# A reordered opening, and the row maxima of two heads side by side in row groups of TensorE

## The chip, the cores and the metric

The kernel runs on the 8 cores of one Trainium2 chip. Each core works alone on two of the sixteen batches and holds all the weights. The metric is the device time of the slowest core in microseconds, the median over the runs shown.

## The reference, cut to what matters

```python
# x: (16, 512, 128); 16 heads of 8 channels; 8 experts of 256, two taken per token
q, k, v = x @ Wq.T + bq, x @ Wk.T + bk, x @ Wv.T + bv          # split into heads
scores = einsum('bqhd,bkhd->bhqk', q, k) * attn_scale[0]       # + a mask (causal within the reordered chunks)
attn = softmax(scores, axis=-1)
x = layernorm(x + (attn @ v) @ Wo.T + bo)
mask, share = top-2 of softmax(x @ Wg), shares scaled to sum 1
h = relu(einsum('ebsd,edh->ebsh', x * mask, W1) + b1)
x = layernorm(x + sum over experts of share * (h @ W2 + b2))
```

## The kernel before

All of it is fp32. A product whose operands must keep their precision runs in the type `F32R` on values split into a high and a low part. A head has 8 channels. Queries and keys are stacked as `SPLIT` = 3 parts of 8 rows, so that one product over 24 rows gives the whole score. A head takes `ROWS` = 32 partitions, a group of `GH` = 4 heads takes 128; there are `NG` = 4 groups for each of 2 batches, 8 in all.

`q_base[:, n, :]` holds the stacked queries of a whole group. `k_head[:, h, :]` holds the keys of one head in its 32 rows and zeros in the others, so that a product over all 128 rows of `q_base` and `k_head[:, h]` picks one head. `high[:, KEYS[n % 2], :]` holds the stacked keys of a whole group. Rows 24 and 25 of a head in `k_head` are ones. They pick up the negated row maximum, which `max_rows` puts into `q_full` through TensorE and `put_rows` on ScalarE.

The scores are computed twice. First TensorE makes them with the queries as the stationary operand (`max_unit`, L733). VectorE adds the mask and reduces each row to its maximum (L1143). Then TensorE makes them with the keys as the stationary operand (`score_unit`, L763). ScalarE takes the exponential (`exp_unit`, L1001), POOL masks the diagonal, and TensorE multiplies by the values (`values`, L778). Both passes cut a head in three units, of 512, 384 + 128 and 256 columns. The order is written out by hand: slots from -13 to the end, one score unit in each of slots 0 to 95. The maxima run 13 to 15 slots ahead of the scores (`max_units`), and `plan()` places all other stages in slots. Each engine goes through the slots in order and waits on semaphores, so a stage that waits holds back all behind it on that engine. Group g's scores begin in slot 12 g. Maxima use three banks of PSUM in turn (SM0, SM1, H), scores three (Y, ST0, ST1).

Opening: SP loads the weights `wqk`, `xT`, `packed` (biases and small constants). ScalarE issues four small DMAs of biases, zeroes eight tiles of `k_head` (L939), scales the query weights (L944). TensorE projects queries and keys of groups 0 and 1 of batch 0 (`project_qk`, L697). ScalarE takes the high parts (`high_qk`, L962), VectorE or POOL the stack (`stack_qk`, L1132 and L609). The keys of groups 0 and 1 are copied into `k_head` by SP's DMAs (`place_keys`) and by ScalarE (L1082). For all other groups the projection runs once more in a compact form (`own`, `project_own`, `split_own`). Its parts are written to the tensor `stacks` in memory (`write_stack`, L497) and read back in the stacked layout (`read_stack`, L510 and L520). On SP's queue follow the loads of the expert weights, `load_w2` and `load_w1` in slot 6 (L474 to L479). ScalarE splits them in eight pieces, `split_high` in slots 24, 29, 34 and so on (L1007), the first four from `w2`.

Of the kernel before, what the change touches and what calls it, by code (L numbers as in the profile page):

```python
# [5 lines left out]
P = 128  # L6
ALU = mybir.AluOpType
ACT = mybir.ActivationFunctionType
AX = mybir.AxisListType
# [76 lines left out]
WARM_UPS = 4  # L86
# [8 lines left out]
def plan():  # L95
# [10 lines left out]
    for gg in range(B * NG):  # L106
# [5 lines left out]
        if gg >= NG:  # L112
            put(first - UNITS * HEADS + UNITS * GH + 1, "read_stack", gg)
# [12 lines left out]
    put(7, "bias_through")  # L126
    put(56, "project_v", 1)
# [68 lines left out]
def moe_attention_kernel(nc, xT_in, x_in, wqk_in, wvo_in, packed_in, w1_in, w2_in, out):  # L196
    PLAN, SLOT_END = plan()
    with ExitStack() as ctx:
# [89 lines left out]

        packed_loaded = sem("packed_loaded")
        wqk_loaded = [sem(f"wqk_loaded{g}") for g in range(NG)]  # L290
# [6 lines left out]
        queries_in = [sem(f"queries_in{g}") for g in range(NG)]  # L297
        one_rows_set = sem("one_rows_set")
# [20 lines left out]
        bias_set = sem("bias_set")  # L319
        wg_set = sem("wg_set")  # L320
# [139 lines left out]
        stacks = nc.dram_tensor("stacks", (B, 2, NG * GH, SPLIT, D, T), F32, kind="Internal").ap()  # L460
# [4 lines left out]
        def _(sp):  # L465
            sp.dma_start(wqk[:, 0], wqk_in[0]).then_inc(wqk_loaded[0], 16)
            sp.dma_start(xT[:, 0, :], xT_in[0]).then_inc(xT_loaded[0], 16)
            sp.dma_start(packed[:, :], packed_in).then_inc(packed_loaded, 16)
            for g in range(1, NG):
                sp.dma_start(wqk[:, g], wqk_in[g]).then_inc(wqk_loaded[g], 16)  # L470
            sp.dma_start(wvo[:, :, :], wvo_in).then_inc(wvo_loaded, 16)
# [20 lines left out]
            def write_stack(b, w):  # L492

                for s in sorted(range(SPLIT), key=lambda s: s == 2 - w):
# [4 lines left out]
            def read_stack(n):  # L499

                b, g = divmod(n, NG)
                sp.wait_ge(stack_out[2 * b + 1], 16 * SPLIT)
                if not b:

                    sp.wait_ge(keys_zeroed[g], ZERO_STEPS[g])
                else:

                    sp.wait_ge(st_done, UNITS * (HEADS * (b - 1) + GH * (g + 1)))
                for j in range(GH):
                    sp.dma_start(k_head[ROWS * j:ROWS * j + SPLIT * D, GH * g + j, :].bitcast(F32),  # L510
                                 stacks[b, 1, GH * g + j].rearrange("s d t -> (s d) t")).then_inc(keys_in[GH * g + j], 16)
# [7 lines left out]
                for j in range(GH):  # L519
                    sp.dma_start(q_base[ROWS * j:ROWS * j + SPLIT * D, n % 3, :].bitcast(F32),  # L520
                                 stacks[b, 0, GH * g + j].rearrange("s d t -> (s d) t")).then_inc(queries_in[g], 16)
# [25 lines left out]
            for n in range(STACKED_GROUPS, NG):  # L547
                read_stack(n)
            stages = {"load_w2": load_w2, "load_w1": load_w1, "write_stack": write_stack, "read_stack": read_stack,
# [6 lines left out]
        def _(pool):  # L556
# [29 lines left out]
            pool.wait_ge(wq_scaled_done, NG)  # L586
            for w in range(2):
# [24 lines left out]
            def split_own(b, w):  # L612
# [3 lines left out]
                if b:  # L616

                    pool.wait_ge(stack_out[w], 16 * SPLIT)
# [59 lines left out]
        def _(pe):  # L678
# [42 lines left out]
            def max_unit(n):  # L721
                b, g, j, u = unit_of(n)
                h = GH * g + j
                if j == 0 and u == 0:
                    if NG * b + g < STACKED_GROUPS:
# [3 lines left out]
                if u == 0:  # L729
                    pe.wait_ge(keys_in[h], 16 * (b + 1))  # L730
                take(max_bank(n)[0], (smax_done, n + 1))
                for i, at in MAX_UNITS[u]:
                    mm = nc.tensor.matmul(max_bank(n)[1][:, at:at + P * (i + 1)],  # L733
# [615 lines left out]
```

## Time and profile before

| | |
|---|---|
| median of 3 runs | 199.07 us (197.75 to 199.35) |
| the profiled execution | 197.0 us |
| its span, slowest core (core 2) | 195.3 us |
| spans of the 8 cores | 190.5, 193.5, 195.3, 188.5, 193.7, 189.7, 194.8, 192.5 us |
| TensorE, VectorE, ScalarE, POOL busy | 163.6, 135.2, 119.8, 85.7 us |
| first `wqk` DMA: issue, to landing | 0.81, 2.5 us |
| `w2` DMA on core 0, to landing | 9.7 us |

Times inside the execution count from the span's start on core 2 where no other core is named. Busy time of TensorE counts matmuls that overlap each other, so a high share is not an engine at its peak. PEclk is the granted clock as a share of 2.4 GHz. A wait for several semaphores is put down to the one that came last by the profile.

### The profile page before, as it was taken

To read this page: it belongs to the slowest core of one execution; us is meant where nothing else is said; L and a number is where in the kernel's file an instruction comes from. 1 tells how busy PE (TensorE), PEld (TensorE's weight loads), DVE (VectorE), ACT (ScalarE), POOL (GpSimd) and SP (SyncE) were. 2 spreads that over 40 slices of the span, in tenths; PEclk is the share of its full clock that TensorE was granted. 3 is DMA by queue.
4 is the path that set the end of the run, shared out by engine and by line. 5 is a ranking of instruction groups with operands and counts; after the bars stand their busy time and mean duration, and the time that the engine had idled before them with its cause. 6 is when DMAs were issued, how large, how long until landed. Compare 5 with 4: busy or idle time off the path is not lost.

```text
span 195.3 us, 3292 instructions; the slowest of 8 cores (188.5 to 195.3 us)
## 1 busy us (share of the span) xinstructions
PE 163.6 (84%) x1019; PEld 110.3 (56%) x1019; DVE 135.2 (69%) x448; ACT 119.8 (61%) x231; POOL 85.7 (44%) x123
## 2 busy tenths in 40 slices
PE   4479979998989999899797998879599957999760
PEld 2258867556565656656555464447366733788430
DVE  4437988868777777775983420998976319899952
ACT  1988269647686676836457684817555609479611
POOL 7424508413746783631235221635705406355412
PEclk9999999999999999999999999999969997599998
DMA  4701773889812020000000006800000096001001
GB/s 84 189 13 33 226 201 84 253 230 315 217 35 76 0 81 3 0 0 0 3 2 0 5 3 124 305 0 3 0 0 0 3 174 257 3 0 54 2 0 54
DMA packets 8545, 14.81 MB, mean 76 GB/s; under 512 B 1536, under 2 KB 2816, under 8 KB 8272
## 3 DMA queue, kind: packets, MB, share of 16 engines
q1 hardware_dynamic: 8384, 14.61, 26.9%
q8 instruction: 8, 0.13, 0.3%
q14 instruction: 9, 0.07, 0.1%
q10 hardware_dynamic: 144, 0.00, 0.0%
HBM read 10.51 MB, written 3.70 MB: 73 GB/s over the span
## 4 chain that ended last, share of the span: by engine, by line
PE 50%; DVE 15%; issue 11%; ACT 9%; DMA 7%; POOL 4%; ACTq 2%; POOLq 1%; DVEq 0%
PE ps L778 9%; PE ps L763 9%; PE ps L733 7%; DMA sbc<-shares 6%; PE ps L862 5%; PE ps L880 4%; DVE hs L1258 4%; DVE ps L1143 3%; PE ps L697 3%; ACT k_head L939 2%; ACT q_full L991 2%; DVE k_head L1251 2%; PE ps L745 2%; ACTq L935 2%; PE ps L708 2%
## 5 line engine op out<-in xcount | busy, mean ns | idle before, releaser
L1143 DVE CUSTOM_DVE_ANT_0 ps<-ps,neg 128x512 f32<-128x512 f32 (+3 forms) x128 | 60.2, 514 | 18.1 <-PE ps L733 17.6
L1001 ACT ACTIVATE probs<-ps 128x512 f32<-128x512 f32 (+1 forms) x96 | 47.6, 530 | 21.5 <-PE ps L763 21.0
L600 POOL TENSOR_SCALAR_AFFINE_SELECT probs<-probs 128x128 f32<-128x128 f32 x64 | 24.6, 406 | 47.4 <-ACT probs L1001 47.4
L763 PE MATMUL ps<-q_full,k_head 128*128 128x512 f32 (+3 forms) x128 | 39.6, 358 | 3.2 <-ACT q_full L991 3.2
L661 POOL TENSOR_TENSOR k_head<-hs,k_head 128x512 fp32r<-128x512 f32 x19 | 27.7, 1467 | 31.9 <-ACT k_head L1052 31.9
L1258 DVE TENSOR_TENSOR hs<-hs,sbc 128x512 f32<-128x512 f32 x32 | 28.6, 925 | 15.3 <-DMA sbc<-shares 15.2
L733 PE MATMUL ps<-k_head,q_base 128*128 128x512 f32 (+3 forms) x128 | 37.5, 336 | 0.0
L763 PEld LDWEIGHTS ps<-q_full,k_head 128*128 128x128 f32 x128 | 22.7, 188 | 18.6 <-ACT probs L1001 9.9
L880 PE MATMUL ps<-k_head,w2h 128*128 128x512 f32 x64 | 26.5, 422 | 2.3 <-DVE k_head L1251 1.0
L1042 ACT ACTIVATE hs<-ps,packed 128x512 f32<-128x512 f32 x32 | 21.8, 686 | 9.9 <-PE ps L862 9.9
L1052 ACT ACTIVATE k_head<-hs 128x512 fp32r<-128x512 f32 x32 | 19.8, 626 | 13.0 <-DVE hs L1258 12.8
L778 PE MATMUL ps<-probs,v_aug 128*32 128x256 f32 (+2 forms) x384 | 26.4, 355 | 0.9 <-POOL probs L600 0.7
L733 PEld LDWEIGHTS ps<-k_head,q_base 128*128 128x128 f32 x128 | 22.4, 193 | 1.8 <-DVE q_base L1132 0.7
L1143 DVE DVE_READ_ACCUMULATOR2_ANT smax<- 128x1 f32 x128 | 17.9, 140 | 0.0
L880 PEld LDWEIGHTS ps<-k_head,w2h 128*128 128x128 f32 x64 | 12.7, 198 | 9.1 <-ACT k_head L1052 3.5
L862 PE MATMUL ps<-y1h,w1h 128*128 128x512 f32 x32 | 13.8, 430 | 3.3 <-ACT hs L1042 3.3
L778 PEld LDWEIGHTS ps<-probs,v_aug 128*32 128x32 f32 x384 | 8.0, 108 | 11.1 <-issue 5.5
L862 PE MATMUL ps<-y1h,w1l 128*128 128x512 f32 x32 | 13.3, 414 | 0.0
L862 PE MATMUL ps<-y1l,w1h 128*128 128x512 f32 x32 | 13.1, 409 | 0.0
L880 PE MATMUL ps<-k_head,w2l 128*128 128x512 f32 x32 | 13.1, 409 | 0.0
L1251 DVE TENSOR_TENSOR k_head<-hs,k_head 128x512 fp32r<-128x512 f32 x13 | 12.0, 921 | 0.1
L697 PE MATMUL ps<-xT,wqk 128*128 128x256 f32 x16 | 7.5, 623 | 5.1 <-ACT wqk L944 3.2
(128 smaller groups left out, 206.7 us busy)
## 6 DMA issues: line engine op xcount, KB each, us to landing
sbc<-shares SPq DMA_DIRECT2D x16, 256.0 KB, 6.5
stacks<-y1h SPq DMA_DIRECT2D x8, 256.0 KB, 3.3
sbc<-w_in SPq DMA_DIRECT2D x2, 1024.0 KB, 10.7
k_head<-stacks SPq DMA_DIRECT2D x24, 48.0 KB
q_base<-stacks SPq DMA_DIRECT2D x24, 48.0 KB
stacks<-y1l SPq DMA_DIRECT2D x4, 256.0 KB, 3.6
wqk<-wqk_in SPq DMA_DIRECT2D x4, 128.0 KB, 4.8
xT<-xT_in SPq DMA_DIRECT2D x2, 256.0 KB, 4.4
```

The lines of the kernel that those rows point to most:

```text
L600: G.affine_select(out=v, in_=v, compare_op=ALU.is_ge, fill=0.0, base=0, pattern=pattern, channel_multiplier=-1).then_inc(causal, 1)
L661: G.tensor_tensor(hs_l[:, U % HB, :], hs[:, U % SB, :], hs_h[:, U % HB, :].bitcast(F32), ALU.subtract).then_inc(hs_l_done, 1)
L733: mm = nc.tensor.matmul(max_bank(n)[1][:, at:at + P * (i + 1)], q_base[:, (NG * b + g) % 3, P * i:P * i + P], k_head[:, h, 0:P * (i + 1)], ...
L763: mm = nc.tensor.matmul(score_bank(n)[:, at:at + T - P * i], k_head[:, GH * g + j, P * i:P * i + P], q_full[:, (NG * b + g) % 2, P * i:T], ...
L778: mm = nc.tensor.matmul(PV[32 * j:32 * j + 32, q:end], v_aug[:, i, head_of(g, j), :], probs[:, n % 2, j, at:at + end - q], start=(piece == ...
L862: mm = nc.tensor.matmul(hidden_bank(U)[1], w[:, at:at + P], y[:, b, :], start=(k == 0), stop=(k == 2))
L880: mm = nc.tensor.matmul(y_bank(b)[1], w[:, C * u:C * u + C], h[:, U % HB, :], start=False, stop=(k == 2 and u == HU - 1))
L1001: A(probs[:, gg % 2, j, at:at + width], score_bank(n)[:, 0:width], ACT.Exp).then_inc(exp_done, 1)
L1042: A(hs[:, U % SB, :], hidden_bank(U)[1], ACT.Relu, bias=b1).then_inc(relu_done, 1)
L1052: A(hs_h[:, U % HB, :], hs[:, U % SB, :], ACT.Identity).then_inc(hs_h_done, 1)
L1143: ins = V.tensor_tensor_reduce(scores, scores, neg[:, T - P * (i + 1):T], 1.0, MASKED, ALU.add, ALU.max, smax[:, GH * g + j, i:i + 1])
L1258: V.tensor_tensor(hs[:, U % SB, :], hs[:, U % SB, :], sbc[:, u // 2, :], ALU.mult).then_inc(hs_done, 1)
```

## The change

Opening. The columns of `packed` that the opening needs (biases, scale) come as a DMA of their own, second on SP's queue; the rest comes later. The four bias gathers move from ScalarE's queue to SP's, behind the last `wqk`. ScalarE zeroes the tiles of group 2 before it scales the weights, and those of group 3 after `split_own(0, ...)`. It computes the biases and their low parts, which VectorE did. `own_bias` is computed by POOL ahead of `own` and not by VectorE. The gate weights are split in slot 40. TensorE runs 8 warm-up products and not 4.

Maxima. They no longer read `k_head` but the whole-group rows in `high`, at the 24 rows of the head. The units of two heads are issued together, in even units only, at rows 0 and 32 or 64 and 96. There are four banks for them (Y is new), and two for the scores, so score n waits for exponential n-2 and not n-3. For groups 2 to 7 the whole-group rows are read back from `stacks` by one more DMA (256 KB a group, `read_stack`), for which each batch's keys are written with a fourth part. The read into `k_head` becomes a stage of its own (`read_keys`), which the scores wait for and not the maxima; `read_stack` of batch 1 moves from slot 12 g - 35 to slot 12 g - 27.

```diff
-WARM_UPS = 4
+WARM_UPS = 8
...
-            put(first - UNITS * HEADS + UNITS * GH + 1, "read_stack", gg)
+            put(first - UNITS * HEADS + UNITS * GH + 1, "read_keys", gg)
+            put(first - 27, "read_stack", gg)
...
+    put(40, "gate_weights")
...
-            return (("SM0", SM[0]), ("SM1", SM[1]), ("H", H))[n % 3]
+            return (("SM0", SM[0]), ("SM1", SM[1]), ("H", H), ("Y", Y))[n % 4]
+        def max_of(n):
+            gg, v = divmod(n, UNITS * GH)
+            pair, u = divmod(v // 2, UNITS)
+            return gg, 2 * pair + v % 2, u
...
-            return (Y, ST[0], ST[1])[n % 3]
+            return ST[n % 2]
...
             sp.dma_start(wqk[:, 0], wqk_in[0]).then_inc(wqk_loaded[0], 16)
+            sp.dma_start(packed[:, 0:BV], packed_in[:, 0:BV]).then_inc(columns_loaded, 16)
             sp.dma_start(xT[:, 0, :], xT_in[0]).then_inc(xT_loaded[0], 16)
-            sp.dma_start(packed[:, :], packed_in).then_inc(packed_loaded, 16)
             for g in range(1, NG):
                 sp.dma_start(wqk[:, g], wqk_in[g]).then_inc(wqk_loaded[g], 16)
+            for g in range(NG):
+                sp.dma_start(bias_in[GH * D * g:GH * D * (g + 1), :], ...).then_inc(own_bias_loaded, 16)
+            sp.dma_start(packed[:, BV:PACKED], packed_in[:, BV:PACKED]).then_inc(packed_loaded, 16)
...
-                for s in sorted(range(SPLIT), key=lambda s: s == 2 - w):
+                for s in sorted(range(SPLIT + w), key=lambda s: s == 2 - w):
...
             def read_stack(n):
                 b, g = divmod(n, NG)
+                sp.wait_ge(stack_out[2 * b + 1], 16 * (SPLIT + 1))
+                if n - 2 < STACKED_GROUPS:
+                    for j in range(GH):
+                        sp.wait_ge(keys_in[GH * (n - 2) + j], 16)
+                sp.wait_ge(sm_done, UNITS * GH * (n - 1))
+                sp.dma_start(high[:, KEYS[n % 2], :].bitcast(F32),
+                             stacks[b, 1, GH * g:GH * g + GH].rearrange("h s d t -> (h s d) t")).then_inc(key_rows_in[n % 2], 16)
...
-            for n in range(STACKED_GROUPS, NG):
-                read_stack(n)
+            read_stack(2)
+            read_keys(2)
+            read_keys(3)
+            read_stack(3)
...
+            pool.wait_ge(own_bias_loaded, 16 * NG)
+            pool.wait_ge(group_of_set, 1)
+            own_in = bias_in.rearrange("p (w g) -> p w g", w=2)
+            link(G.tensor_tensor(own_in, own_in, group_of[:, :].unsqueeze(1).broadcast_to([P, 2, NG]), ALU.mult))
+            link(G.tensor_tensor(own_in[:, :, 0:2], own_in[:, :, 0:2], own_in[:, :, 2:4], ALU.add))
+            link(G.tensor_tensor(own_bias[:, :], own_in[:, :, 0], own_in[:, :, 1], ALU.add))
+            G.tensor_tensor(own_bias[:, 0:1], own_bias[:, 0:1], packed[:, SCALE:SCALE + 1], ALU.mult).then_inc(own_bias_set, 1)
...
             def max_unit(n):
+                if n % 2:
+                    return
+                gg, _, u = max_of(n)
...
+                for m in (n, n + 1):
+                    take(max_bank(m)[0], (smax_done, m + 1))
+                for part, (i, at) in enumerate(MAX_UNITS[u]):
+                    for m in (n, n + 1):
+                        r = slice(ROWS * max_of(m)[1], ROWS * max_of(m)[1] + SPLIT * D)
+                        mm = nc.tensor.matmul(max_bank(m)[1][:, at:at + P * (i + 1)],
+                                              q_base[r, gg % 3, P * i:P * i + P],
+                                              high[r, KEYS[gg % 2], 0:P * (i + 1)], ...)
...
-                if n >= 3:
-                    pe.wait_ge(exp_done, n - 2)
+                if u == 0:
+                    pe.wait_ge(keys_in[GH * g + j], 16 * (b + 1))
+                if n >= 2:
+                    pe.wait_ge(exp_done, n - 1)
...
             act.wait_ge(one_rows_set, 1)
-            for h in range(STACKED_GROUPS * GH, HEADS):
-                A(tiles(k_head[:, h, :]), ...).then_inc(keys_zeroed[h // GH], 1)
+            zero_keys(2)
+            act.wait_ge(columns_loaded, 16)
+            scale_queries(0)
+            A(bias[:, 1, :], packed[:, BK:BK + NG], ACT.Identity)
+            A(bias[:, 0, :], packed[:, BQ:BQ + NG], ACT.Identity, scale=packed[:, SCALE:SCALE + 1]).then_inc(bias_scaled, 1)
+            act.wait_ge(bias_scaled, 1)
+            for w in range(2):
+                A(bias_lo[:, w, :], bias[:, w, :], ACT.Identity, scale=packed[:, LO_Q + w:LO_Q + w + 1]).then_inc(bias_set, 1)
+            act.wait_ge(bias_set, 2)
+            for g in range(1, NG):
+                scale_queries(g)
...
             for w in (1, 0):
                 split_own(0, w)
+            zero_keys(3)
```

## Rows read from the trace of the kernel before

**Rows 1.** The chain that ended last: start us, us, what.
```profile
4.06 1.28 ACT L939
...
10.80 3.75 PE ps L697 x8
...
25.62 0.47 PE ps L763
...
133.44 0.70 PE ps L880 x3
```

**Rows 2.** Timeline of the opening: start us, us, engine, line, operation, output and input, count.
```profile
1.53 2.08 PE L907 MATMUL ps<-k_head 128*128 128x512 f32 x4 [1.53 <-DVE k_head L1103]
...
5.36 5.00 ACT L939 ACTIVATE k_head<-ident,one_rows 128x512 fp32r<-128x512 f32 x8
...
10.27 1.26 ACT L944 ACTIVATE wqk<-wqk,packed 128x128 f32<-128x128 f32 x4
...
11.44 0.76 ACT L962 ACTIVATE high<-ps,bias_lo,packed 128x512 fp32r<-128x512 f32 x1
```

**Rows 3.** Timeline, from the first maximum to the first negation.
```profile
14.50 0.80 PE L733 MATMUL ps<-k_head,q_base 128*128 128x512 f32 x1
...
15.33 0.70 DVE L1143 CUSTOM_DVE_ANT_0 ps<-ps,neg 128x512 f32<-128x512 f32 x1 [0.89 <-PE ps L733]
...
16.29 1.28 POOL L609 TENSOR_TENSOR high<-hs,high 128x512 fp32r<-128x512 f32 x1 [3.14 <-ACT high L962]
...
23.49 0.18 DVE L1158 TENSOR_SCALAR nmax<-smax 128x16 fp32r<-128x16 f32 x1
```

**Rows 4.** Stretches: us; busy of PE, PEld, DVE, ACT, POOL (count); PEclk, DMA, GB/s.
```profile
46.70:57.60 10.90, 10.31 (x85) 6.38 (x85) 8.39 (x35) 7.81 (x17) 6.77 (x11) 1.00 0.60 175
```

**Rows 5.** Timeline of slot 3 of a group: maximum, then values.
```profile
49.08 0.40 PE L733 MATMUL ps<-k_head,q_base 128*128 128x512 f32 x1
...
49.41 0.64 PE L778 MATMUL ps<-probs,v_aug 128*32 128x256 f32 x8
```

**Rows 6.** Timeline of SP's queue, and ScalarE's first split of `w2`.
```profile
20.04 1.23 SPq L497 DMA_DIRECT2D stacks<-y1h  x2
...
24.43 2.10 SPq L510 DMA_DIRECT2D k_head<-stacks  x4
27.28 2.74 SPq L520 DMA_DIRECT2D q_base<-stacks  x4
30.12 1.53 SPq L510 DMA_DIRECT2D k_head<-stacks  x4
...
37.56 0.98 SPq L474 DMA_DIRECT2D sbc<-w_in  x1
...
47.74 0.62 ACT L1007 ACTIVATE w2h<-sbc 128x512 fp32r<-128x512 f32 x1
```

**Rows 7.** The tile `w_in`, core 2, 37 to 38.6 us: the `w2` load.
```profile
DMA to landing us min/median/max: 9.4/9.4/9.4
```

**Rows 8.** Line L1007 on core 0, 40 to 60 us: idle before it, us and times.
```profile
  DMA sbc<-w_in: 0.2, 1
```

**Rows 9.** Groups by shape: the smallest ScalarE operation: busy us, mean ns, idle.
```profile
L1030 ACT ACTIVATE el<-lsub 128x32 f32<-128x32 f32 x2 | 0.5, 230 | 0.7 <-DVE lsub L1217 0.7
```

**Rows 10.** The tile `wqk`, 3.2 to 4.2 us: the last two of its loads.
```profile
L470 SPq DMA_DIRECT2D wqk<-wqk_in x2: 608/667/726, 2.8 to 3.6; - x2
...
DMA to landing us min/median/max: 5.0/5.1/5.3
```

**Rows 11.** The tile `w_in`, core 5, 37 to 38.6 us: the `w2` load.
```profile
DMA to landing us min/median/max: 8.3/8.3/8.3
```

**Rows 12.** Timeline of TensorE after two idle times (the idle time in brackets).
```profile
141.45 0.63 PE L827 MATMUL ps<-ident,o_tok 128*128 128x128 f32 x4 [2.43 <-issue]
...
162.38 0.51 PE L862 MATMUL ps<-y1h,w1h 128*128 128x512 f32 x1 [3.32 <-ACT hs L1042]
```

**Rows 13.** Stretches after these idle times, columns as in the fourth group.
```profile
141.00:147.00 6.00, 5.55 (x20) 3.72 (x21) 4.04 (x8) 2.91 (x5) 0.42 (x1) 0.72 0.00 0
163.00:169.00 6.00, 6.00 (x13) 3.05 (x12) 6.00 (x6) 3.79 (x8) 3.72 (x3) 0.51 0.23 84
```

More of the change, by code:

```diff
@@ L297, in moe_attention_kernel @@
         queries_in = [sem(f"queries_in{g}") for g in range(NG)]
+        key_rows_in = [sem(f"key_rows_in{n}") for n in range(2)]
         one_rows_set = sem("one_rows_set")
@@ L520, in read_stack, with read_keys @@
                     sp.dma_start(q_base[ROWS * j:ROWS * j + SPLIT * D, n % 3, :].bitcast(F32),
-                                 stacks[b, 0, GH * g + j].rearrange("s d t -> (s d) t")).then_inc(queries_in[g], 16)
+                                 stacks[b, 0, GH * g + j, 0:SPLIT].rearrange("s d t -> (s d) t")).then_inc(queries_in[g], 16)
+            def read_keys(n):
+                b, g = divmod(n, NG)
+                sp.wait_ge(stack_out[2 * b + 1], 16 * (SPLIT + 1))
+                if not b:
+                    sp.wait_ge(keys_zeroed[g], ZERO_STEPS[g])
+                else:
+                    sp.wait_ge(st_done, UNITS * (HEADS * (b - 1) + GH * (g + 1)))
+                for j in range(GH):
+                    sp.dma_start(k_head[ROWS * j:ROWS * j + SPLIT * D, GH * g + j, :].bitcast(F32),
+                                 stacks[b, 1, GH * g + j, 0:SPLIT].rearrange("s d t -> (s d) t")).then_inc(keys_in[GH * g + j], 16)
             def spread(b):
@@ L721, in max_unit @@
             def max_unit(n):
[L722 to L725, printed above, removed]
+                if n % 2:
+                    return
+                gg, _, u = max_of(n)
+                b, g = divmod(gg, NG)
+                if n % (UNITS * GH) == 0:
+                    if gg < STACKED_GROUPS:
+                        pe.wait_ge(*stacked(2 * g))
                         pe.wait_ge(*stacked(2 * g + 1))
@@ L753, in score_unit @@
                 if n == 0:
-                    for m in (0, 2, 3):
+                    for m in (2, 3):
                         pe.wait_ge(*stacked(m))
@@ L925, in _ @@
                 elif slot < 0:
-                    keep_warm(Y)
+                    pe.wait_ge(*stacked(2))
+                    keep_warm(ST[0])
                 run(stages, slot)
@@ L931, in _, with zero_keys, scale_queries @@
             A = nc.scalar.activation
-            for g in range(NG):
-                act.dma_start(bias_in[GH * D * g:GH * D * (g + 1), :],
-                              packed_in.rearrange("(j r) c -> j r c", r=ROWS)[:, 0:D, BQ:BQ + 2 * NG]).then_inc(own_bias_loaded, 16)
-            act.wait_ge(one_rows_set, 1)
-            for h in range(STACKED_GROUPS * GH, HEADS):
-                A(tiles(k_head[:, h, :]), ident[:, :].unsqueeze(1).broadcast_to([P, NT, P]),
-                  ACT.Identity, bias=one_rows[:, h % GH:h % GH + 1], scale=0.0).then_inc(keys_zeroed[h // GH], 1)
-            act.wait_ge(packed_loaded, 16)
-            for g in range(NG):
+            def zero_keys(g):
+                for j in range(GH):
+                    A(tiles(k_head[:, GH * g + j, :]), ident[:, :].unsqueeze(1).broadcast_to([P, NT, P]),
+                      ACT.Identity, bias=one_rows[:, j:j + 1], scale=0.0).then_inc(keys_zeroed[g], 1)
+            def scale_queries(g):
                 act.wait_ge(wqk_loaded[g], 16)
@@ L1110, in _, with gate_weights @@
                 V.memset(iota[:, e:e + 1], float(e))
[L1111 to L1125 removed]
+            V.tensor_copy(ident_r[:, :], ident[:, :]).then_inc(ident_r_set, 1)
+            dve.wait_ge(bias_set, 2)
+            def gate_weights():
+                dve.wait_ge(packed_loaded, 16)
+                wg = packed[:, WG:WG + E]
+                link(V.tensor_copy(wg_r[:, 0, :], wg))
+                V.tensor_tensor(wg_r[:, 1, :], wg, wg_r[:, 0, :].bitcast(F32), ALU.subtract).then_inc(wg_set, 1)
             def stack_qk(n):
```

62 lines of the change are left out of this document (22 added, 40 removed).

## The prediction

> **What bounds the kernel now.** I read the list of cores first. The profiled core is the slowest, and the cores differ by up to 7 us although they run the same program (the table above). The profiled run took 197.0 us against this core's span of 195.3, so 1.7 us lie outside the span. It is 2.1 us under the median of the runs shown, 199.07, so I work out differences on the trace and add them to 199.07.
>
> Next the chain of waits over the opening. ScalarE issues four small DMAs, loads its table, zeroes eight key tiles, and only then scales the weights that TensorE waits for [rows 1, 2]. The first maximum starts at 14.50 [rows 3], the first score at 25.62 [rows 1]. In between VectorE is the bound: its 12 reductions of group 0 run from 15.33 to the negation at 23.49 [rows 3].
>
> Then the timeline of a steady group, 46.7 to 57.6. TensorE is busy for 10.31 of 10.9 us, VectorE for 8.39, ScalarE for 7.81 [rows 4]. In slots 2 to 7 TensorE goes from score to maximum to values without a wait that matters. At the end of the group the order is last maximum, negation, `max_rows`, `q_full`, next score; in between score, maximum and values follow each other as in [rows 5].
>
> Last the queue of SyncE, which nothing in the chain names. It issues without a gap from 27.28 until `w2` at 37.56 [rows 6]. `w2` lands 9.4 us later, at 46.96 [rows 7], and ScalarE's first split of it (`split_high`, slot 24) starts at 47.74 [rows 6]. ScalarE runs in order, so that slack is 0.8 us. On core 0 it is already gone: the split waited 0.2 us for the DMA [rows 8].
>
> **The opening, step by step.** ScalarE loses its DMA issues (0.81 to 4.06), so the table load of 1.28 can end near 2.1. Four of the eight zeroings stay, at 5.00/8 = 0.625 each: 4.6. The new column load is second on SP, behind `wqk[0]`, which lands 2.5 after its issue at 0.81 (the table above), so 3.3. The columns should be there by 4.6. Scaling group 0 takes 0.31 (1.26/4 apart), to 4.9. The two bias and two low-bias operations come from VectorE. The nearest small ScalarE row is 230 ns [rows 9], and each pair waits for a semaphore: 1.2 together, 6.1. Then three more scalings, the last of which needs `wqk[3]`. Today that is issued at 3.6 and lands 5.3 later, at 8.9 [rows 10]; with packed rows, `wvo` and the second `xT` behind it, it can land as early as 3.6 + 2.5 = 6.1. I take 7.2, so `high_qk(0)` starts at 7.5 (bounds 6.4 to 9.2) against 11.44 [rows 2].
>
> TensorE does not delay this. Eight warm-ups at 2.08/4 = 0.52 last from 1.53 to 5.7, about when `xT` lands (now 5.57, with one DMA more ahead of it and 146 KB less). Each projection half took 0.94 (3.75 for four). Even so, with `xT` at 5.7, keys are done by 7.6 and queries by 9.5. If the warm-ups bring the later pace, half of it, queries are done by 7.6 [rows 1].
>
> From `high_qk(0)` to the first maximum: the second `high_qk` 0.65 later, its 0.79, VectorE's 0.75 and 0.06 of handoff, 2.25 in all. Before it was 3.06, as TensorE was late. First maximum 9.75, first reduction 10.4. The 12 reductions need 1.82 per head at full rate (0.67 + 0.52 + 0.25 + 0.38 from start to start), 7.3 instead of the 8.1 measured. Negation 0.4, then 1.73 to the score as now [rows 1, 3]: **first score at 19.9, 5.7 earlier**.
>
> What was moved is covered until then. `zero_keys(3)`, 2.5 us, now lies behind ScalarE's split at about 15.3 and ends at 17.8, before `put_rows` at 19.1; without that 1.3 of cover it would delay the score by what it overruns. The four bias gathers (0.63 each) move to SP behind `wqk[3]`, 4.2 to 6.7, and push `wvo` and the second `xT` back by that and the packed rest. Neither is used before slot -2. Their four operations on POOL cost 1.2 ahead of `own`: own weights near 11, and TensorE comes to them at 10.8. It may wait there 0 to 1 us while VectorE has four units queued, so I charge nothing. `gate_weights` in slot 40 is two operations of 0.16 in VectorE's idle time.
>
> **SP's queue decides what is kept.** Group 1's keys are ready 5.6 after `high_qk(0)`, at 13.1 instead of 17.57 (16.29 + 1.28, [rows 3]), so 4.5 earlier. SP then issues four copies and seven writes instead of six (+0.6, as two took 1.23 [rows 6]). Hence the query rows of group 2 are read at 23.3 instead of 27.28, only 4.0 earlier. Behind that come `read_keys(2)` (2.10 at 24.43, which before was issued in the shadow of the write it waited for), the whole-group row read of group 3 (0.5) and one more write for batch 1 (0.6). So `w2` is issued at 37.56 - 4.0 + 3.2 = **36.8** and lands at 46.2. Slot 24, which wants it, would come at 47.74 - 5.7 = 42.0. ScalarE stands for about 4 us and everything behind it with it. At slot 24 the gain of 5.7 is cut to 47.74 - 46.2 = **1.5 us**. Bounds: SP at its shortest issues (0.38 each, as in the keys of group 3 [rows 6], instead of 0.5) and the shortest landing of the eight cores, 8.3 [rows 11], give 42.9 and a gain of 4.8; a landing of 9.7 (core 0) and `wqk[3]` as late as now give 48.2 and nothing.
>
> What is late next: TensorE gets through slots 24 to 26 and then waits for the exponential of slot 25, idle from about 43.3 to 47.4. Where TensorE stood 2.43 us, until 141.45, its clock fell from 2.4 to 1.2 GHz a little after it went on, granted 0.72 from 141 to 147, so 6 x 0.28 = 1.7 us not granted. After 3.32 us idle at 162.38 it was 0.51 from 163 to 169, 2.9 us [rows 12, 13]. Range 0 to 2.9; I take half of 1.7, **+0.8**, as ScalarE and POOL have caught up but set some of these slots. The Trainium skill ("TensorE: Matmul & The Clock Gate", "Why this matters for your kernels") asks that TensorE have no gaps of more than about 3 us; the rows of this core show a fall after less.
>
> **The pairs.** Two heads use row groups 0 and 32, or 64 and 96, of both operands, with two banks at once. The 1280 columns of a head cost 0.53 us at 0.213 per 512 (three follow each other in 0.70 [rows 1]), so if both run side by side a group saves 4 x 0.53 / 2 = 1.1. Against it stands a change of the array's shape ahead of and behind each of six pairs. No row shows this shape. The nearest is values after a maximum: the maximum begins at 49.08, streams 0.21, values begin at 49.41 [rows 5]. So 0.12 of drain and about 0.11 of unhidden weight load, 0.23 per change, six times 1.4. In slots 2 to 7, where values run too, the maxima of half a group less their second run save 0.53 (2560 columns become 1280) and three pairs put one more change of shape each and an unhidden load in the way, 3 x 0.23 = 0.7: +0.2. The last maximum now goes in slot 7 and not 8, which brings the negation some 0.3 forward, but `max_rows` stands in slot 10 behind slot 9's pair, which takes that back. I take +0.1 per group for four groups, **+0.4**; bounds per group -0.6 (the whole tail is won) to +0.8 (no overlap). The Trainium skill ("TensorEngine Tiling (Array Packing)", "Key Properties") says that changing the tiling mode drains TensorE; the gap before values agrees, and it speaks against short pairs.
>
> Score banks fall from three to two: score n waits for exponential n-2. In slots 2 to 7 that is long done. In slots 0, 1, 9 and 10, where three scores follow closely, it costs 0.1, which the tail hides. VectorE's fourth bank costs nothing.
>
> **Sum.** -1.5 + 0.8 + 0.4 = -0.3, so 198.8 us from 199.07 (on this trace 196.7 from 197.0).
>
> **The rivals.**
> A, the gain is kept: SP's issues get short in a quieter queue, `w2` lands at 43 to 44.5, TensorE stands under 2 us and keeps its clock, and the tail of each group is won. -4 - 0.2 x 4 = -4.8: about 194.3. For it: the key reads of group 3 took 0.38 each [rows 6]. Against: a write takes 0.6 wherever it stands. Chance 0.33.
> B, slower: the pairs don't overlap, so the saving is gone and the changes of shape stay. 0.8 x 6 groups + 0.8 - 1.5 = +4.1: 203.2. It decides from 0.4 us per group on. Chance 0.16. The Trainium skill ("TensorE: Matmul & The Clock Gate", "Part 3") has small row tiles running together; were it so here without exposed loads, slots 2 to 7 would save about 0.5 and rival A gets likelier.
> C, slower by the clock alone: the long wait costs the 2.9 seen after 162.38 and `w2` lands late, -0.4 + 2.9 + 0.4 = +2.9: 202.0. It decides if TensorE stands over 4 us. Chance 0.08.
> D, mine: the opening is faster and `w2` takes it. Chance 0.43.
>
> **How the numbers follow.** D spans 197 to 201 by its bounds (-1.5 to +1.5 around the sum). The range reaches into A down to 194.5 and into B and C up to 202.8, leaving out some 2 in 10. Faster by over 1% (below 197.1, about what a measurement tells from no change) is A and a little of D: 0.36. Slower by over 1% (above 201.1) is B, C less their mild ends: 0.24. Within 1%: 0.40.
>
> **What would show it.** `high_qk(0)` near 7.5 and the first score near 20. On ScalarE's first split of `w2`, an idle time of 2 to 4 us with the DMA `w_in` as releaser, and SP's issue near 36.8. TensorE's granted clock below 1.0 near 48. Groups after that of 11.0 to 11.2 us, pairs whose two matmuls start together. If `w2` is issued before 35, or the split shows no wait, the prediction is wrong and A holds. If groups take 11.5 or more, it is B.

## The result, and the profile after

| | before | after |
|---|---|---|
| median, range (4 runs each, same chip) | 198.93 us (197.75 to 199.35) | 230.58 us (228.15 to 233.34) |
| ratio, 95% interval | | 1.160 (1.148 to 1.173) |
| the profiled execution, span of its slowest core | 197.0, 195.3 us | 233.3, 231.6 us (core 6) |
| spans of the 8 cores | 188.5 to 195.3 us | 213.1 to 231.6 us |
| granted clock, mean of a core | 0.964 to 0.993 | 0.724 (core 6) to 0.811 (core 3) |

The changed kernel is 31.7 us slower. The forecast was 198.8 us, and no rival came near. Some executions, the profiled one after and all with 32 rows or with added products among them, ran with one half of the chip's cores slowed by some per cent, and the loss does not come from that, as the two undisturbed ones after took 230.23 and 230.93 us. The busy time, the granted clock and the chain (shares of the waits and work that ended last) of the profile's page show where to look (after, core 6):

```profile
PE 211.1 (91%) x1023; PEld 126.7 (55%) x1023; DVE 133.2 (58%) x441; ACT 122.9 (53%) x235; POOL 86.2 (37%) x127
PEclk9955555555555555555555589999999799999998
PE 65%; issue 9%; DVE 9%; ACT 4%; DMA 4%; POOL 3%; POOLq 0%; ACTq 0%; DVEq 0%
```

VectorE, ScalarE and POOL were busy about as long as before (135.2, 119.8 and 85.7 us in the table above). TensorE alone went from 163.6 to 211.1, and its clock row reads 5 from about 12 to 134 us. The stretches say it in numbers (columns as in [rows 4]: the stretch, its length, busy time and count of PE, PEld, DVE, ACT and POOL, PEclk, DMA share, GB/s):

```profile
12.00:30.00 18.00, 17.12 (x53) 10.73 (x51) 9.17 (x41) 7.96 (x15) 5.06 (x4) 0.50 0.58 162
60.00:90.00 30.00, 30.00 (x148) 14.97 (x151) 14.56 (x62) 13.77 (x28) 11.59 (x19) 0.50 0.13 37
90.00:130.00 40.00, 40.00 (x199) 22.10 (x192) 17.98 (x72) 17.21 (x35) 12.37 (x21) 0.50 0.10 28
140.00:170.00 30.00, 27.23 (x225) 15.59 (x221) 16.07 (x54) 20.11 (x40) 11.87 (x20) 1.00 0.23 72
```

From 60 to 130 us TensorE is never idle, and it is granted half of its clock, 1.2 GHz, for all of it. VectorE drops to a busy share of 14.56/30 = 49%, against 8.39/10.9 = 77% in [rows 4]. So TensorE is the bound, and it is slow although it has no gap. Its timeline in a steady group answers to [rows 5]:

```profile
61.42 0.79 PE L774 MATMUL ps<-high,q_base 24*128 24x384 f32 x4
62.14 1.22 PE L808 MATMUL ps<-q_full,k_head 128*128 128x512 f32 x3
63.30 0.58 PE L774 MATMUL ps<-high,q_base 24*128 24x256 f32 x2
63.80 0.58 PE L808 MATMUL ps<-q_full,k_head 128*128 128x256 f32 x1
64.31 1.08 PE L823 MATMUL ps<-probs,v_aug 128*32 128x256 f32 x8
```

The products with the values, which the change does not touch, take 1.08 for eight where they took 0.64 [rows 5]. What the half clock costs is read from the start of `q_full` on ScalarE, one for each group of four heads. Before (core 2), and then after (core 3, the fastest core), the first three groups and the last:

```profile
24.87 0.60 ACT L991 ACTIVATE q_full<-ps 128x512 fp32r<-128x512 f32 x1 [4.02 <-PE ps L747]
35.08 0.60 ACT L991 ACTIVATE q_full<-ps 128x512 fp32r<-128x512 f32 x1 [0.67 <-PE ps L747]
46.06 0.60 ACT L991 ACTIVATE q_full<-ps 128x512 fp32r<-128x512 f32 x1 [0.81 <-PE ps L747]
...
105.32 0.60 ACT L991 ACTIVATE q_full<-ps 128x512 fp32r<-128x512 f32 x1 [0.40 <-PE ps L747]
```

```profile
19.83 0.60 ACT L1048 ACTIVATE q_full<-ps 128x512 fp32r<-128x512 f32 x1 [1.78 <-PE ps L790]
32.53 0.60 ACT L1048 ACTIVATE q_full<-ps 128x512 fp32r<-128x512 f32 x1 [0.68 <-PE ps L790]
49.99 0.60 ACT L1048 ACTIVATE q_full<-ps 128x512 fp32r<-128x512 f32 x1 [0.68 <-PE ps L790]
...
115.76 0.60 ACT L1048 ACTIVATE q_full<-ps 128x512 fp32r<-128x512 f32 x1
126.25 0.63 ACT L1048 ACTIVATE q_full<-ps 128x512 fp32r<-128x512 f32 x1
```

The opening did what it was to do: group 0 starts at 19.83, 5.0 earlier. (On cores 0, 1 and 4 it starts at 19.9 to 20.2, on 2, 5 and 7 at 21.6 to 22.0, and on core 6, whose clock has already fallen, at 26.77.) Then a group takes 17.46 us (32.53 to 49.99) against 10.98. Over all eight, core 3 loses 26.0 us from group 0 to group 7 (19.83 to 126.25, against 24.87 to 105.32), and its full clock returns near 102. Behind that the pairs go on at the full clock, and group 6 takes 10.49 (115.76 to 126.25), no more than the 10.97 of before. Core 6, at half clock from the opening on, has the last `q_full` at 146.36, 41 us later than before. Behind it the cores need 85 to 87 us to the end, and before needed 90. The whole loss lies in the stretch of the maxima and scores.

The opening of core 3, whose clock held there, beside [rows 1 to 3] (start us, us, engine, line, operation):

```profile
6.34 1.13 ACT L990 ACTIVATE wqk<-wqk,packed 128x128 f32<-128x128 f32 x3 [0.59 <-DMA wqk<-wqk_in]
7.38 1.43 ACT L1019 ACTIVATE high<-ps,bias_lo,packed 128x512 fp32r<-128x512 f32 x2
9.82 0.50 PE L774 MATMUL ps<-high,q_base 24*128 24x512 f32 x2 [1.29 <-DVE q_base L1185]
15.50 2.55 ACT L984 ACTIVATE k_head<-ident,one_rows 128x512 fp32r<-128x512 f32 x4
18.43 0.18 DVE L1212 TENSOR_SCALAR nmax<-smax 128x16 fp32r<-128x16 f32 x1
20.68 0.47 PE L808 MATMUL ps<-q_full,k_head 128*128 128x512 f32 x1 [0.88 <-ACT q_full L1048]
```

`high_qk(0)` starts at 7.38 (forecast 7.5), the first maximum at 9.82 (9.75), the first score at 20.68 (19.9). The first maximum also shows what a pair is. Two products of 512 columns end 0.50 us after the first began; at this place of the opening one alone took 0.47 (the first experiment below, core 3), and the same two over all 128 rows took 0.71, one behind the other (the third experiment, core 0):

```profile
9.43 0.71 PE L774 MATMUL ps<-high,q_base 128*128 128x512 f32 x2 [1.02 <-DVE q_base L1185]
```

So the two of a pair run side by side. The Trainium skill says so of products in different row groups ("TensorE: Matmul & The Clock Gate", "The mechanism"), and this trace agrees.

### The profile page after: what moved, and what is told of

Read it like the earlier page. It is cut to its first block, busy times and chain, and to the rows that moved or that the text cites. A ratio compares the mean times of both kernels' runs of the same rounds, so it can differ in the third digit from the quotient of the medians.

```text
span 231.6 us, 3370 instructions; the slowest of 8 cores (213.1 to 231.6 us)
## 1 busy us (share of the span) xinstructions
PE 211.1 (91%) x1023; PEld 126.7 (55%) x1023; DVE 133.2 (58%) x441; ACT 122.9 (53%) x235; POOL 86.2 (37%) x127
## 4 chain that ended last, share of the span: by engine, by line
PE 65%; issue 9%; DVE 9%; ACT 4%; DMA 4%; POOL 3%; POOLq 0%; ACTq 0%; DVEq 0%
PE ps L808 19%; PE ps L823 13%; PE ps L774 12%; DVE hs L1312 4%; PE ps L744 3%; DMA sbc<-shares 3%; PE ps L908 3%; PE ps L790 2%; PE ps L926 2%; PE ps L953 2%; DVE k_head L1305 2%; PE ps L753 1%; PE ps L788 1%; POOL k_head L697 1%; PE ps L864 1%
## 5 line engine op out<-in xcount | busy, mean ns | idle before, releaser
L1058 ACT ACTIVATE probs<-ps 128x512 f32<-128x512 f32 (+1 forms) x96 | 49.1, 525 | 56.7 <-PE ps L808 56.2
L808 PE MATMUL ps<-q_full,k_head 128*128 128x512 f32 (+3 forms) x128 | 57.4, 518 | 2.3 <-ACT probs L1058 1.2
L808 PEld LDWEIGHTS ps<-q_full,k_head 128*128 128x128 f32 x128 | 31.4, 277 | 32.4 <-issue 16.1
L823 PE MATMUL ps<-probs,v_aug 128*32 128x256 f32 (+2 forms) x384 | 37.6, 485 | 0.4 <-POOL probs L636 0.4
L1312 DVE TENSOR_TENSOR hs<-hs,sbc 128x512 f32<-128x512 f32 x32 | 29.1, 938 | 11.4 <-DMA sbc<-shares 10.9
L774 PE MATMUL ps<-high,q_base 24*128 24x512 f32 (+3 forms) x128 | 33.0, 561 | 2.1 <-DVE q_base L1185 2.1
L774 PEld LDWEIGHTS ps<-high,q_base 24*128 24x128 f32 x128 | 16.3, 280 | 17.4 <-issue 11.4
L926 PEld LDWEIGHTS ps<-k_head,w2h 128*128 128x128 f32 x64 | 12.2, 190 | 10.3 <-issue 5.0
L823 PEld LDWEIGHTS ps<-probs,v_aug 128*32 128x32 f32 x384 | 9.3, 129 | 12.8 <-issue 10.5
L655 POOL TENSOR_TENSOR y1l<-hs,y1h 128x512 fp32r<-128x512 f32 x4 | 5.1, 1274 | 18.8 <-ACT y1h L1030 16.5
L1305 DVE TENSOR_TENSOR k_head<-hs,k_head 128x512 fp32r<-128x512 f32 x13 | 10.9, 836 | 0.1
## 6 DMA issues: line engine op xcount, KB each, us to landing
sbc<-w_in SPq DMA_DIRECT2D x2, 1024.0 KB, 10.4
```

Of the source, the lines that this page charges most:

```text
L774: mm = nc.tensor.matmul(max_bank(m)[1][:, at:at + P * (i + 1)], q_base[r, gg % 3, P * i:P * i + P], high[r, KEYS[gg % 2], 0:P * (i + 1)], ...
L808: mm = nc.tensor.matmul(score_bank(n)[:, at:at + T - P * i], k_head[:, GH * g + j, P * i:P * i + P], q_full[:, (NG * b + g) % 2, P * i:T], ...
L823: mm = nc.tensor.matmul(PV[32 * j:32 * j + 32, q:end], v_aug[:, i, head_of(g, j), :], probs[:, n % 2, j, at:at + end - q], start=(piece == ...
L926: mm = nc.tensor.matmul(y_bank(b)[1], w[:, C * u:C * u + C], h[:, U % HB, :], start=False, stop=(k == 2 and u == HU - 1))
L1058: A(probs[:, gg % 2, j, at:at + width], score_bank(n)[:, 0:width], ACT.Exp).then_inc(exp_done, 1)
L1312: V.tensor_tensor(hs[:, U % SB, :], hs[:, U % SB, :], sbc[:, u // 2, :], ALU.mult).then_inc(hs_done, 1)
```

## The experiments

The theory after this reading: products that use few of the 128 rows let the clock fall and keep it down, however busy TensorE is. The rivals: the opening does it; the two score banks, the added DMAs or their waits do it; or the changes of the array's shape do it.

**The two halves alone.** The first kernel is before with the opening's hunks only (core of the edit):

```diff
-WARM_UPS = 4
+WARM_UPS = 8
+            sp.dma_start(packed[:, 0:BV], packed_in[:, 0:BV]).then_inc(columns_loaded, 16)
+            zero_keys(2)
+            scale_queries(0)
...
+            zero_keys(3)
```

> The changed opening on the kernel before, with the maxima as before (128 rows, one head at a time, three banks for maxima and three for scores). Theory 1 (the 24-row maxima let TensorE's clock fall): clock 0.95 or more through the attention; first score near 20.5 instead of 25.6. Theory 2 of my prediction (the w2 load takes the gain back): ScalarE's first split of w2 waits 2 to 4 us for that DMA, time 196.5 to 199.5. Rival (the reordered opening itself starts the fall of the clock): granted clock at 0.5 from 12 to 30 us on, time above 210.

The second is before with all the hunks of the maxima, the banks and the reads:

```diff
-                                          q_base[:, (NG * b + g) % 3, P * i:P * i + P],
-                                          k_head[:, h, 0:P * (i + 1)], start=True, stop=True, skip_group_check=True)
+                                              q_base[r, gg % 3, P * i:P * i + P],
+                                              high[r, KEYS[gg % 2], 0:P * (i + 1)], ...)
```

> The maxima side by side on the opening of before. Theory 1: the clock is at 0.5 from the first groups to about the end of the maxima, 225 to 238 us. Rival (opening is the cause): 197 to 203 us with a clock of 0.95 or more.

Measured: the opening alone 191.88 us, ratio 0.971 (0.963 to 0.978). The maxima alone 234.52 us, ratio 1.184 (1.173 to 1.196), with mean clocks of 0.776 to 0.815. By the ratios that is -5.8 and +36.5 of 198 us, whose sum of 30.7 is near the 31.7 of the whole change. So the opening keeps its full gain when it is alone, and the loss is all of the other half. Two lines of the timeline of the opening alone (core 2) answer to [rows 6]:

```profile
32.38 0.95 SPq L482 DMA_DIRECT2D sbc<-w_in  x1
...
41.92 0.62 ACT L1033 ACTIVATE w2h<-sbc 128x512 fp32r<-128x512 f32 x1
```

SP comes to `w2` 5.2 earlier, the split starts 5.8 earlier, and no idle time stands in front of it.

**Only the rows.** The changed kernel, where each maximum uses all 128 rows of the same tiles. It then sums the products of four heads. Order, banks, columns, DMAs and waits stay.

```diff
-                        r = slice(ROWS * max_of(m)[1], ROWS * max_of(m)[1] + SPLIT * D)
+                        r = slice(0, P)
```

> The changed kernel with each product of the maxima over all 128 rows of the queries and of the group's keys: it sums four heads, so the maxima are not those of one head and the output is not the reference's. Same banks, order, waits and transfers as the change; the two of a pair can no longer run at once. Theory 1: clock 0.95 or more, 195 to 201 us. Rival (score banks, order and waits of the change are the cause, the clock only follows them): 220 or more, clock under 0.85.

Measured: 196.36 us (196.21, 196.52), ratio 0.992 (0.982 to 1.001). One line, 34 us less than the changed kernel, and the clocks are back at 0.950 to 0.991. The DMAs, banks and waits are all still there, so they are not the cause. But with the few rows this edit also takes away that pairs run side by side, and the changes of shape.

**The rows without the pairs.** Before, with its opening, banks, order and tiles; only the rows of each maximum are cut to the 24 of its head, one head at a time:

```diff
+                r = slice(ROWS * j, ROWS * j + SPLIT * D)
                 for i, at in MAX_UNITS[u]:
                     mm = nc.tensor.matmul(max_bank(n)[1][:, at:at + P * (i + 1)],
-                                          q_base[:, (NG * b + g) % 3, P * i:P * i + P],
-                                          k_head[:, h, 0:P * (i + 1)], start=True, stop=True, skip_group_check=True)
+                                          q_base[r, (NG * b + g) % 3, P * i:P * i + P],
+                                          k_head[r, h, 0:P * (i + 1)], start=True, stop=True, skip_group_check=True)
```

> The kernel before with one edit: each maximum over the head's own 24 rows instead of all 128, still one head at a time and in the same order. Theory 1 (few rows, not pairs): clock near 0.5 in the attention, 225 to 245 us. Rival (it is the pairing: two at once, or the change of the array's shape): the shape changes as often as in the pairs or more, but no two run at once; if only simultaneous running lowers the clock, it stays over 0.95 and the time is 199 to 205 us.

Measured: 287.77 us (285.37, 290.18) against 198.37, far above the 245 that was expected at most. The same products over fewer rows cost some 45%. No pair, no new bank and no new DMA is in it. The same stretch of core 6, then of core 1, and the timeline of TensorE on core 6 show that the recorded clock can't be read alone:

```profile
60.00:90.00 30.00, 30.00 (x113) 14.43 (x113) 12.29 (x46) 9.77 (x20) 5.89 (x13) 1.00 0.25 74
```

```profile
60.00:90.00 30.00, 30.00 (x125) 14.71 (x121) 11.02 (x42) 9.80 (x19) 7.55 (x13) 0.50 0.05 14
```

```profile
60.13 0.80 PE L764 MATMUL ps<-q_full,k_head 128*128 128x512 f32 x1
60.85 0.79 PE L734 MATMUL ps<-k_head,q_base 24*128 24x512 f32 x1
61.58 0.69 PE L764 MATMUL ps<-q_full,k_head 128*128 128x384 f32 x1
```

Core 6 is recorded at 1.00 and core 1 at 0.50, yet both get through the same small number of products (113 and 125 in 30 us), and a score of 512 columns takes 0.80 on core 6, where the trace of before has 0.47 [rows 1]. The durations are those of the half clock. The mean clocks of the cores (0.991, 0.680, 0.995, 0.977, ...) don't go with their spans (all 275.5 to 288.5 us).

**Full rows given back.** The changed kernel with one more product ahead of each pair, over all 128 rows and 512 columns, into a bank that the pair then overwrites:

```diff
+                nc.tensor.matmul(max_bank(n)[1][:, 0:T], q_base[:, gg % 3, 0:P], high[:, KEYS[gg % 2], 0:T],
+                                 start=True, stop=True, skip_group_check=True)
```

> The changed kernel with one more product per pair, over all 128 rows and 512 columns, into the bank that the pair then overwrites: 48 more products, 0.21 us each at full clock. Theory 1 (what keeps the clock is enough work over all rows): the clock comes back to 0.93 or more in the attention and the time is 196 to 206 us, in spite of more work. Rival (each change of the array's shape, or the narrow product as such, lowers the clock): the clock stays near 0.5 there and the time is 235 to 250 us.

Measured: 206.23 us (203.69 to 208.14). There are 48 pairs. In the trace of before, products of 512 columns that follow each other at the full clock start 0.23 us apart (core 2, 133.51, 133.75 and 133.98), so this adds about 48 x 0.23 = 11 us of work to TensorE, and the kernel runs 24 us faster. Pairs, shape changes, banks and reads are as in the changed kernel. Two stretches of core 7:

```profile
30.00:60.00 30.00, 29.41 (x211) 16.45 (x210) 21.09 (x88) 19.41 (x40) 14.61 (x27) 0.99 0.71 206
60.00:90.00 30.00, 29.58 (x224) 16.66 (x222) 20.75 (x88) 20.32 (x43) 16.44 (x28) 1.00 0.20 56
```

224 products in 30 us instead of 148, at 1.00. What it is over the kernel with all rows, 206.23 - 196.36 = 9.9, is near the 11 of the added products. The changes of shape fall as a cause, and the clock stands.

**How many rows.** The changed kernel with 32 rows, and before with 64 rows per maximum:

```diff
-                        r = slice(ROWS * max_of(m)[1], ROWS * max_of(m)[1] + SPLIT * D)
+                        r = slice(ROWS * max_of(m)[1], ROWS * max_of(m)[1] + ROWS)
```

> The changed kernel with the maxima over the head's whole row group of 32 rows and not its 24 (the 8 more are zeros on the query side). Theory 1: nearly the same few rows, so 226 to 234 us, clock 0.75 to 0.80. Rival (a row group not filled is what costs): clock above 0.93, under 203 us.

```diff
+                r = slice(2 * ROWS * (j // 2), 2 * ROWS * (j // 2) + 2 * ROWS)
```

> The kernel before with each maximum over the 64 rows that hold the head and its neighbour (zeros there), one head at a time. Theory 1, if the rows count in proportion: between 24 rows (288 us) and 128 rows (198 us); clock mixed between cores, 205 to 275 us. Rival (any product that does not fill the array is as bad as 24 rows): 280 us or more.

Measured: 225.82 us (223.66, 227.98), as expected but for 0.2, and 279.03 us (277.82 to 283.15), between the two ranges that were expected. That the loss would shrink in proportion to the rows was wrong: 64 rows cost 80 us, 24 rows 89. The clock is kept or lost, there is little between. It is not lost at one place either. Core 5 of the kernel with 64 rows held it for 30 us longer than its core 2:

```profile
30.00:60.00 30.00, 29.59 (x150) 16.56 (x149) 20.23 (x79) 17.93 (x36) 10.58 (x21) 0.94 0.61 183
60.00:90.00 30.00, 30.00 (x126) 13.92 (x125) 11.79 (x44) 10.77 (x21) 8.81 (x14) 0.50 0.06 14
```

While the clock held there, the first two groups took 12.46 and 13.31 us, against 10.20 and 10.97 on core 5 of before. So few rows one head at a time have a second, smaller price, some 2.3 us a group at the full clock. What it consists of was not traced; the changes of the array's shape are one candidate.

**What the opening's gain is made of.** The opening alone, with four warm-ups as before:

```diff
-WARM_UPS = 8
+WARM_UPS = 4
```

> The changed opening alone, with 4 warm-up products as before instead of 8. If the gain of 6 us comes from ScalarE's earlier start, it stays but for the slower pace of the projections: 192 to 194.5 us, first maximum 0.5 to 2 us later. Rival (the longer warm-up is most of it): 196 us or more.

Measured: 194.40 us, ratio 0.978 (0.966 to 0.990), against 0.971 with eight. Most of the gain is ScalarE's earlier start. The warm-ups' share, some 1.5 us, is inside the intervals, but the traces show it: the first maximum starts at 10.3 to 11.6 us over the eight cores, where with eight warm-ups it starts at 9.4 to 9.8 on seven of them.

**The `w2` step, with the clock kept.** The prediction's own step can be tested on the kernel with all rows. There core 3 shows it at its largest; what ScalarE's split of `w2` (L1064) waited for between 38 and 55 us, then the stretches around it:

```profile
its engine sat idle before it (us, times) until:
  DMA sbc<-w_in: 3.3, 1
```

```profile
42.00:46.00 4.00, 3.88 (x29) 3.01 (x28) 3.63 (x15) 2.86 (x6) 1.54 (x4) 1.00 0.85 222
46.00:50.00 4.00, 0.47 (x9) 0.14 (x1) 0.55 (x4) 1.37 (x3) 0.00 (x0) 0.83 1.03 305
50.00:54.00 4.00, 4.00 (x22) 1.63 (x22) 1.41 (x4) 1.22 (x3) 2.01 (x3) 0.50 0.90 299
54.00:58.00 4.00, 4.00 (x27) 2.04 (x23) 1.63 (x8) 1.50 (x3) 2.95 (x4) 0.50 0.41 109
```

The split waits 3.3 us, TensorE stands for 3.5 of the 4 us from 46 to 50, and its clock falls to 0.50 behind it, as forecast. Group 2 of this core takes 19.40 us (`q_full` at 43.57 and 62.97). On core 0 the wait is 0.2, and yet group 2 takes 13.58 there. TensorE stands for the whole-group row read of group 4, which was issued at 41.01 and landed 11.6 us later, beside the loads of `w2` and `w1`:

```profile
52.72 0.70 PE L774 MATMUL ps<-high,q_base 128*128 128x512 f32 x2 [1.97 <-DMA high<-stacks]
```

The next kernel issues `load_w2` right behind `read_keys(2)`, ahead of the reads of group 3:

```diff
-    put(6, "load_w2")
...
             read_keys(2)
+            load_w2()
             read_keys(3)
```

> The kernel with maxima over all 128 rows (its output is not the reference's, as there), and the load of w2 issued right after read_keys(2), some 9 us earlier. There the split of w2 waited 0.2 to 3.3 us for the load. Theory (that load takes back a part of the opening's gain): no wait at the split, no fall of the clock near 50 us, 193 to 195.5 us against 196.4. Rival (the wait only hides another, or the load hurts the reads of the stacks): 195.8 us or more.

Measured: 195.18 us, ratio 0.987 (0.979 to 0.995). No core's split waits for `w2` any more. That is 1.2 us less than with the wait, inside both intervals. The wait for the rows of group 4, which the prediction did not name, is still there. It was 1.8 to 2.0 us on two cores and is now 2.2 to 3.0 us on five. On core 0 the maxima of group 4 wait for their queries, and the clock falls behind that (granted 0.64 from 54 to 58 us):

```profile
44.05 0.34 SPq L522 DMA_DIRECT2D high<-stacks  x1
44.95 1.54 SPq L532 DMA_DIRECT2D q_base<-stacks  x4
...
52.82 0.74 PE L774 MATMUL ps<-high,q_base 128*128 128x512 f32 x2 [2.24 <-DMA q_base<-stacks]
```

These reads are issued behind four key reads that take 3.50 us, and the row read lands 8.3 us after its issue, with the DMA engines busy for 0.95 of the time from 46 to 50 us. The last kernel below has the same order and banks with the reads of before. Its group 2 takes 10.8 us on every core, and its time is 192.37.

**The banks and the order, at the full clock.** The opening alone with four banks for the maxima and two for the scores:

```diff
-            return (("SM0", SM[0]), ("SM1", SM[1]), ("H", H))[n % 3]
+            return (("SM0", SM[0]), ("SM1", SM[1]), ("H", H), ("Y", Y))[n % 4]
...
-            return (Y, ST[0], ST[1])[n % 3]
+            return ST[n % 2]
```

> The changed opening alone (191.9 us) with four banks for the maxima and two for the scores, the maxima as before in all else. My prediction charged the banks nothing: 191.5 to 193 us. Rival (two score banks bind TensorE to ScalarE): 194 us or more.

Measured: 195.67 us, ratio 0.987 (0.982 to 0.992) against 0.971: the banks cost 3.3 us by the ratios (0.0165 x 199), as the rival had it. (The edit also brings the waits that go with these banks, and another bank for the warm-up products between the maxima.) On core 3 TensorE waits for an exponential where it did not before; its timeline in group 0:

```profile
24.57 0.50 PE L786 MATMUL ps<-q_full,k_head 128*128 128x384 f32 x2 [0.97 <-ACT probs L1036]
...
27.95 0.50 PE L786 MATMUL ps<-q_full,k_head 128*128 128x384 f32 x2 [0.98 <-ACT probs L1036]
```

Group 0 takes 11.96 us from `q_full` to `q_full` instead of 10.21 (core 3 of both). The first `q_full` is 0.7 later (19.77 against 19.09), and groups 1, 2, 3 and 6 take 0.1 to 0.2 more each, which makes 3.1 us at the last `q_full` (102.64 against 99.51).

Then the order of pairs over all 128 rows of `k_head`, on top of the opening, once with three banks each and once with four and two:

```diff
-                b, g, j, u = unit_of(n)
...
+                if n % 2:
+                    return
+                gg, _, u = max_of(n)
...
+                for m in (n, n + 1):
```

> The changed opening, with the maxima over all 128 rows of k_head and three banks each as before, but in the order of the change: the units of two heads together, in even units only. Looked for: a version that beats the opening alone (191.9). In the kernel with maxima over all rows of high, the time between the q_full copies of groups 5 and 6 was 12.3 us instead of 14.1, which the banks did not bring. If the order brought it, 189.5 to 191 us. Rival (with three banks the second of a pair waits for VectorE, which takes it back): 192 us or more.

> The same with four banks for the maxima and two for the scores (195.7 us without the order of pairs). If order and banks add up: 193 to 194.5 us. If four banks are what the pairs need: under 191 us.

Measured: 191.30 us, ratio 0.969 (0.960 to 0.978), and 192.37 us, ratio 0.977 (0.966 to 0.987). Each lies between the two ranges that were expected. The order of pairs costs nothing at full rows, and with it the two score banks cost less, 0.007 x 199 = 1.5 us, which the intervals do not tell from nothing. The last of these has the order and the banks of the changed kernel and keeps its clock (1.00 from 60 to 90 us). The fastest kernels here are the opening alone and this order with three banks each, both 3% faster than before.

## Why the prediction was wrong

**The step that failed** is the price of the pairs: "I take +0.1 per group for four groups, +0.4", with bounds of -0.6 to +0.8 per group. It was worked out at the full clock. What pairs cost there is small: on core 3 group 6, at the full clock, took 10.49 us with pairs, 10.97 before and 10.58 in the same order over all rows, and group 0, most of it at the full clock, 12.70 against 11.61 in the same order and banks over all rows. But a group at the half clock took 6.5 us more than before, and core 6 ran from about 12 to 134 us at it. That is a missing mechanism and not a size: in the sum and in rival C the clock could only fall behind an idle time of TensorE, because the falls of [rows 12, 13] stand behind one. On core 6 it stayed down from 60 to 90 us while TensorE was busy 30.00 of 30 us. Edits show the cause from both sides. Cutting the rows of before to 24 brings the loss without the pairs; using all rows, or adding full-row products, in the changed kernel takes it away.

**Rival B** ended on the right side by a wrong mechanism. It said that the pairs don't overlap, and gave 203.2. They do overlap. "If groups take 11.5 or more, it is B" was a sign that could not tell B from the clock. The sign of rival A failed as well: the split of `w2` showed no wait on any core, and the kernel was 32 us slower.

**The opening** came out as worked out: 7.38, 9.82 and 20.68 against 7.5, 9.75 and 19.9. The last is 0.8 late, and 0.7 of it is one term: the 12 reductions start at 10.33 (forecast 10.4) and the negation at 18.43, so they took 8.1 as before ([rows 3]) and not the 7.3 of their full rate. That is core 3. "TensorE does not delay this" failed on cores 2, 5 and 7, where the first maximum starts at 11.6 to 12.0: on core 7 `xT` lands 1.2 us later than on core 3, TensorE stands 1.20 for it, and its next twelve products take 4.74 us instead of 3.27.

**SP's queue.** `w2` was issued at 37.09 on core 3, forecast 36.8. In the changed kernel nothing waited for it, as the half clock had made slot 24 later still. With the clock kept the wait came (0.2 to 3.3 us over the cores, forecast 4), and on core 3 so did the fall of the clock behind it. What the forecast missed is that `w2` was not alone. Taking its wait away gained 1.2 us, as the wait for the rows of group 4 stayed. Taking away all that the other half adds to SP's queue, with order and banks kept, gives the ratio 0.977 instead of 0.992, some 3.0 us, and on core 3 group 2 takes 10.77 us instead of 19.40. (The intervals of the two ratios overlap a little.) So the price on record, 5.7 - 1.5 = 4.2 and 0.8 for the clock, is high beside the median and low beside that core, and no run separates its terms. The opening alone lost nothing there, so the cap came from the reads and waits of the other half.

**The banks.** The price of 0.1 was too low: 3.3 us with the old order, about 1.5 with the order of pairs. "In slots 2 to 7 that is long done" failed: the two waits for an exponential of 0.97 and 0.98 us stand in slots 4 and 7 of group 0.

With the clock taken out (all rows), the rest of the change gives 196.4, within 1% of before on the side of a gain, and inside the range on record. That is no credit to the forecast: the kernel it was made for is the one that lost its clock.

What stays open: why a clock that is down comes back near 102 us on core 3 and near 134 on core 6, with pairs still to come, and why cores of one run lose it at different places (core 3 near 29 us, core 6 near 12). On all eight cores the return lies between slot 56 and the seventh `q_full`, where TensorE has work over all rows that the groups ahead lack (on core 3 the eight products of batch 1's values, 99.06 to 100.97, stand just ahead of it). That fits the cause, but was not tested. On core 6 TensorE had stood 2.05 us, until 10.20, ahead of the fall; in the kernel with all rows core 2 stood 1.95 us at the same place and kept its clock. On core 3 two waits of TensorE for ScalarE stand ahead of the fall, of 0.91 and 0.70 us, at 25 and 28 us. The kernel with the same banks and order at full rows has two like them (core 3, timeline), and it keeps its clock:

```profile
24.77 0.50 PE L790 MATMUL ps<-q_full,k_head 128*128 128x384 f32 x2 [0.86 <-ACT probs L1040]
...
27.87 0.51 PE L790 MATMUL ps<-q_full,k_head 128*128 128x384 f32 x2 [0.75 <-ACT probs L1040]
```

So such waits alone don't do it; whether they set the moment was not tried.

## What to carry to other kernels

Before products are cut to fewer rows of the array, price what the clock does to everything else on TensorE: here the pairs did run side by side, which by the working could save at most 1.1 us a group, and at half the clock a group lost 6.5. Where a kernel feeds zero rows to keep a product full, those rows may be what holds the clock; test the cut alone, in one line, before building on it. And read a clock from the durations of a product that the edit does not touch.

## What the runs showed of the hardware

- Maxima over 24, 32 or 64 of 128 rows, beside scores and values over all 128, left TensorE at 1.2 GHz at a busy share of 100%: 287.8 us (24 rows, one head at a time), 279.0 (64), 225.8 (pairs of 32), 230.6 (pairs of 24), against 191 to 199 with all rows.
- Adding about 11 us of full-row products to TensorE made the kernel 24 us faster.
- Two products of 512 columns in different row groups and banks took 0.50 us together; over all 128 rows the two took 0.71, and one alone 0.47.
- At the full clock, group 6 took 10.49 us with pairs of 24 rows and 10.58 with the same order over all rows.
- The recorded clock read 1.00 on cores whose products took the durations of half speed (0.80 us for 512 columns). The Trainium skill warns that these records are unreliable ("TensorE: Matmul & The Clock Gate", "Seeing it yourself"); the products of core 6 in the kernel with 24 rows show it.
